# A transformer block on one core: lambda applied to a second copy of the values instead of to the outputs

## The edit

`v` holds for each head 34 columns: 16 values, a one, the 16 values times minus lambda, a one. GpSimd writes the second 16 once per batch, at step 10 of the iteration before they are used. The output matmul of the first map reads 32 columns from the head's start, that of the second map 32 columns from its column 17; both windows run into columns that nobody reads afterwards. ScalarE copies two pairs (512 columns) from `p_out` at once, without a factor, and the VectorE steps that built the factors in the set-up are gone.

```diff
+VS = 2 * (2 * DH + 1)
...
-SETUP_SILU, SETUP_SCALES, SETUP_LAM, SETUP_MASKS, SETUP_SCALE, SETUP_DONE = 3, 4, 6, 7, 13, 23
+SETUP_SILU, SETUP_SCALES, SETUP_LAM, SETUP_MASKS, SETUP_SCALE, SETUP_DONE = 3, 4, 6, 7, 9, 19
...
-        v = sb("v", [P, 2, NT, NH, VW])
+        v = sb("v", [P, 2, NT * NH * VS + 16])
...
+        v_heads = v[:, :, 0:NT * NH * VS].rearrange("p a (n k) -> p a n k", k=VS)
...
                 if g == 0:
                     wait(pe, v_ready, b)
+                    wait(pe, v_signed, b)
...
+                        at = (tile * NH + 2 * g + j // 2) * VS + j % 2 * (2 * DH + 1)
                         m = nc.tensor.matmul(p_out[32 * j:32 * j + 32, g % 2, SEQ - n:SEQ],
-                                             v[:, b.par, tile, 2 * g + j // 2, :], src,
+                                             v[:, b.par, at:at + VW], src,
                                              start=(tile == 0), stop=(tile == 1))
...
-                for k in range(2):
-                    g = 2 * q + k
-                    m = nc.scalar.activation(ot[:, q // 2, 2 * (q % 2) + k, :], p_out[:, k, :], ACT.Copy,
-                                             scale=out_scale[:, g:g + 1])
-                m.then_inc(ot_ready.sem, 1)
+                nc.scalar.copy(ot[:, q // 2, 2 * (q % 2):2 * (q % 2) + 2, :], p_out[:]).then_inc(ot_ready.sem, 1)
...
-                spread = probs[:, 1, 0:2, :].rearrange("p a k -> p (a k)")
-                step(V.memset(spread, 1.0))
-                step(V.tensor_copy(spread.rearrange("p (g j t d) -> p (g j) t d", j=2, t=2, d=VW)[:, :, 1, 0:2 * DH],
-                                   neg_lam[:].unsqueeze(2).to_broadcast([P, NH, 2 * DH])))
-                by_row = spread.rearrange("p (g k) -> p g k", g=PAIRS)
-                step(V.tensor_tensor(by_row, by_row, idf[:].unsqueeze(1).to_broadcast([P, PAIRS, P]), ALU.mult))
-                step(V.reduce_sum(out_scale[:], by_row, AX.X))
...
-            G.memset(v[:, :, :, :, 2 * DH:2 * DH + 1], 1.0).then_inc(setup_g, 1)
+            G.memset(v_heads[:, :, :, 2 * DH:VS:2 * DH + 1], 1.0).then_inc(setup_g, 1)
...
+                    if s == 10 and active(bV):
+                        if bV.c == 0:
+                            pool.wait_ge(setup_v, SETUP_SCALE)
+                        wait(pool, v_ready, bV)
+                        heads = v_heads[:, bV.par].rearrange("p (t h) k -> p t h k", t=NT)
+                        G.tensor_tensor(heads[:, :, :, 2 * DH + 1:4 * DH + 1], heads[:, :, :, 0:2 * DH],
+                                        neg_lam[:].unsqueeze(1).unsqueeze(3).to_broadcast([P, NT, NH, 2 * DH]),
+                                        ALU.mult).then_inc(v_signed.sem, 1)
```

More of the change, by code:

```diff
@@ L152, in adaln_block @@
         neg_lam = sb("neg_lam", [P, NH])
-        out_scale = sb("out_scale", [P, PAIRS])
         ct = sb("ct", [P, NB])
@@ L269, in adaln_block @@
         v_ready = ev("v_ready")
+        v_signed = ev("v_signed")
         max_ps = ev("max_ps", NBANKS)
@@ L378, in mix_free @@
                     return
-        v_view = v[:].rearrange("p a t h k -> p (a t h k)")
+        v_heads = v[:, :, 0:NT * NH * VS].rearrange("p a (n k) -> p a n k", k=VS)
+        v_view = v[:].rearrange("p a k -> p (a k)")
         rows_in = v_view[:, 0:RING * 2 * RW].rearrange("p (r t k) -> p r t k", r=RING, t=2)
@@ L1059, in body @@
                 bL, bA, bV, b1, b2, bC, bW, bR = (i.plus(d) for d in (3, 2, 1, 1, 0, -1, -2, -3))
-                if i.c == 0:
-                    act.wait_ge(setup_v, SETUP_SCALE)
                 if 0 <= i.c - 2 < 3 * WEIGHT_PARTS:
@@ L1113, in body @@
                         wait(act, pv_done, bV.plus(-2))
-                        nc.scalar.copy(v[:, bV.par, :, :, 0:2 * DH].rearrange("p t h d -> p (t h) d"),
+                        nc.scalar.copy(v_heads[:, bV.par, :, 0:2 * DH],
                                        p_mix[:, 0, :].rearrange("p (j d) -> p j d", d=2 * DH)).then_inc(v_ready.sem, 1)
@@ L1503, in body @@
             def body(i):
-                bA, b2, bC, bW, bR = (i.plus(d) for d in (2, 0, -1, -2, -3))
+                bA, bV, b2, bC, bW, bR = (i.plus(d) for d in (2, 1, 0, -1, -2, -3))
                 if i.c == -1:
```

## The computation

```python
def _L0_attn_ref(X, W_q, W_k, W_v, W_o, lambda_q1, lambda_k1, lambda_q2, lambda_k2, rms_scale):
    ...
    Q = split_heads(X @ W_q.T)          # 16 heads of 2 * 8
    K = split_heads(X @ W_k.T)
    V = split_heads(X @ W_v.T)          # 16 heads of 16
    Q1, Q2 = (Q[..., :dh], Q[..., dh:])
    K1, K2 = (K[..., :dh], K[..., dh:])
    lam = jnp.exp(jnp.sum(lambda_q1 * lambda_k1, -1)) - jnp.exp(jnp.sum(lambda_q2 * lambda_k2, -1)) + LAMBDA_INIT
    ...
    attn = jax.nn.softmax(A1, -1) - lam * jax.nn.softmax(A2, -1)
    O = jnp.einsum('bhqk,bhkd->bhqd', attn, V)
    rms = jnp.sqrt(jnp.mean(O * O, -1, keepdims=True) + EPS)
    O = O / rms * rms_scale * (1.0 - LAMBDA_INIT)
    O = O.transpose(0, 2, 1, 3).reshape(B, N, H * 2 * dh)
    return O @ W_o.T

x = L0_attn_X
h = _layernorm(x, axis=-1) * (1 + ca) + sa
x = x + ga * _L0_attn_ref(h, ...)
h = _layernorm(x, axis=-1) * (1 + cb) + sb
x = x + gb * _L0_ffn_ref(h, ...)        # routed to the best 2 of 8 experts
return x
```

## Baseline

| | |
|---|---|
| time, median of 3 runs | 1440.26 us (1437.94 to 1440.57) |
| profiled execution, its own time / span | 1440.18 / 1438.4 us |
| busy: PE, DVE, ACT, POOL | 1322.1 (92%), 1101.8 (77%), 967.6 (67%), 843.2 (59%) us |
| chain that ended last: PE, DVE, issue, POOL, ACT | 75%, 11%, 5%, 2%, 1% |
| mean granted TensorE clock | 0.963 of full speed |
| L1030, the scaled copies of p_out, 128x256 | 256 of 472 ns, 106.6 us |
| L557, an activation from PSUM, 128x512 | 142 of 598 ns |
| L884, output matmuls | 4096, 11% of the chain |

### One profiled run, no edit

How to read it: one execution, slowest core, us unless ns; L and a number is a source line. 1 busy time by engine, 2 the same in 40 slices (tenths; PEclk the granted TensorE clock), 3 DMA queues, 4 the chain that set the end, 5 groups by cost and what they waited for, 6 DMA issues and landing times.

```text
span 1438.4 us, 41325 instructions
## 1 busy us (share of the span) xinstructions
PE 1322.1 (92%) x13806; PEld 1069.3 (74%) x13807; DVE 1101.8 (77%) x2820; ACT 967.6 (67%) x2036; POOL 843.2 (59%) x1254
## 2 busy tenths in 40 slices
PE   2899999999999999999999999997299999999974
PEld 1577777777777777777777777765199999999973
DVE  6778788888888888887888888883466766666647
ACT  2477778787788778788787877875255555556530
POOL 3255676776767767676767767675423434443436
PEclk9999999999999999999999999997599999999995
DMA  5445455454455644443444434415421211111119
GB/s 137 116 108 146 116 138 140 121 155 121 138 134 131 141 111 124 121 123 101 124 125 108 126 104 121 116 50 96 68 56 50 57 51 53 51 52 53 53 53 323
DMA packets 168965, 155.09 MB, mean 108 GB/s; under 512 B 20387, under 2 KB 146217, under 8 KB 168788
## 3 DMA queue, kind: packets, MB, share of 16 engines
q1 hardware_dynamic: 148168, 124.53, 33.9%
q0 software_dynamic: 8640, 16.93, 3.9%
q10 hardware_dynamic: 11984, 11.42, 2.8%
HBM read 87.64 MB, written 66.07 MB: 107 GB/s over the span
## 4 chain that ended last, share of the span: by engine, by line
PE 75%; DVE 11%; issue 5%; DMA 3%; POOL 2%; SPq 1%; ACT 1%; DVEq 0%; POOLq 0%; ACTq 0%
PE p_out L884 11%; PE p_mix L522 9%; PE p_exp L492 7%; PE p_max L492 7%; PE p_max L833 7%; PE p_exp L861 6%; PE p_mix L900 4%; PE p_mix L894 4%; PE p_max L841 3%; DVE mx L1245 3%; PE p_max L835 3%; PE p_exp L867 3%; PE p_max L844 3%; DVE mx L1248 2%; PE p_mix L988 2%
## 5 line engine op out<-in xcount | busy, mean ns | idle before, releaser
L1040 ACT ACTIVATE probs<-p_exp 128x512 f32<-128x512 f32 x768 | 447.7, 603 | 134.3 <-PE p_exp L861 117.3
L1485 POOL TENSOR_SCALAR_AFFINE_SELECT probs<-probs 128x256 f32<-128x256 f32 (+1 forms) x768 | 366.7, 486 | 275.2 <-ACT probs L1040 260.9
L1245 DVE TENSOR_REDUCE mx<-p_max 128x2 f32<-128x512 f32 x512 | 351.1, 687 | 137.1 <-PE p_max L835 135.9
L669 POOL DMA_INDIRECT pair_out<-probs,v x142 | 140.3, 988 | 217.1 <-ACT probs L566 193.4
L884 PE MATMUL p_out<-probs,v 128*32 128x256 f32 (+1 forms) x4096 | 221.1, 333 | 15.1 <-POOL probs L1485 8.1
L833 PE MATMUL p_max<-kt,qt 96*128 96x256 bf16 x1024 | 198.1, 274 | 22.0 <-DMA kt<-k_parts 11.2
L861 PE MATMUL p_exp<-qt,kt 100*128 100x256 bf16 x1024 | 195.5, 272 | 0.0
L884 PEld LDWEIGHTS p_out<-probs,v 128*32 128x32 f32 x4096 | 112.4, 109 | 86.1 <-POOL probs L1485 24.6
L1248 DVE TENSOR_REDUCE mx<-p_max 128x4 f32<-128x512 f32 x256 | 172.8, 675 | 0.6 <-PE p_max L844 0.5
L1495 POOL DMA_INDIRECT rows_sorted<-h,idx x128 | 132.5, 1035 | 40.9 <-issue 19.1
L557 ACT ACTIVATE ot<-p_exp 128x512 f32<-128x512 f32 x142 | 85.0, 598 | 83.7 <-PE p_exp L492 79.4
(11 more groups left out here) (168 smaller groups left out, 2775.5 us busy)
## 6 DMA issues: line engine op xcount, KB each, us to landing
qt<-q_parts SPq DMA_DIRECT2D x64, 384.0 KB
q_parts<-part_h SPq DMA_DIRECT2D x96, 128.0 KB, 2.0
kt<-k_parts SPq DMA_DIRECT2D x128, 96.0 KB
v<-rows_sorted SPq DMA_DIRECT2D x71, 130.0 KB, 2.2
q_parts<-part_m SPq DMA_DIRECT2D x64, 128.0 KB, 2.0
kt<-k_parts SPq DMA_DIRECT2D x128, 64.0 KB
kt<-pair_out SPq DMA_DIRECT2D x16, 512.0 KB, 10.0
mods<-mod_rows SPq DMA_DIRECT2D x32, 192.0 KB
```

Source lines behind the costliest of these rows:

```text
L669: nc.gpsimd.indirect_dma_start(pair_out, bass.IndirectOffsetOnAxis(rows_in[:, j.slot, t, DIM:DIM + 1].bitcast(U32), 0), rows_out[:, j.slot ...
L1040: nc.scalar.activation(probs[:, g % 2, k, :], p_exp[:, k, :], ACT.Exp, scale=SCALE).then_inc(exp_done.sem, 1)
L1245: m = V.reduce_max(mx[:, w, 1, :, h8:h8 + 1].rearrange("p t o -> p (t o)"), p_max[:, bank, :].rearrange("p (t k) -> p t k", t=2), AX.X, ne ...
L1485: G.affine_select(out=blocks, in_=blocks, compare_op=ALU.is_ge, fill=zero, base=0, pattern=[[0, 2 if k < 2 else 4], [1, P]], channel_multi ...
```

## Forecast, written ahead of the run

TensorE was taken to bound the kernel, about 29.7 us per batch, except about 7 us through VectorE's row maxima. 1440.3 - 3.5 (set-up) + 9.6 (multiplication) gave about 1446 us, range 1432 to 1456.

## Timing with the edit

Change in run time: -0.27%.

The changed kernel takes 1435.37 us (median of 7 runs, 1433.84 to 1435.91), the kernel before 1440.26 us beside it (7 runs). The ratio is 0.9973, with a 95% interval of 0.9964 to 0.9983. It is faster by 4.9 us by the medians and by 3.9 us (2.4 to 5.2) by the ratio, where a loss of 6 us was forecast. The profiled execution took 1433.84 us, its span is 1432.1 us, 6.3 us under that of before.

The account below looks back on a forecast made before the run.

Parts of the forecast that it names:

- The set-up: In the set-up four VectorE steps go, with TensorE waiting behind them; the first maximum can start at about 31: minus 3.5 us.
- The multiplication: GpSimd's added multiplication delays a small VectorE operation 0.8 us against 0.48 idle: about 0.3 us lost per batch, 9.6 over 32.
- ScalarE is 1% of the chain, so I give this nothing.: ScalarE's output copies: two of 0.47 us become one of about 0.60, some 0.3 us four times a batch, counted as nothing.
- The other side, "VectorE isn't held up, or the batches absorb it": In the batches the multiplication costs nothing; only the set-up's gain and a little from ScalarE stay, about 1436 us.
- The assumption on the weights: At the matmuls, whose number and size stay: weights starting at odd columns were assumed to load as fast.
- The row on which the prediction rested: Timeline row: a small VectorE SBUF operation of 0.17 us took 4.52 beside a 3.51 us memset, read as standing still.

## Afterwards

### Why the prediction was wrong

The main cause of the measured outcome: in each steady batch the shorter ScalarE copies give TensorE 0.30 us, which GpSimd's multiplication takes back through VectorE, so that the set-up's saving is kept, and with it about 1.4 us that the copies save in the first four batches. Batches are timed here by the copy of the values, which ScalarE makes once per batch. With only the copies changed a batch took 29.33 us instead of 29.64; in the changed kernel without the multiplication it took 29.33 too, and with it 29.64 again. With the four set-up steps put back, the changed kernel was as slow as the kernel before (ratio 0.9998, interval 0.9987 to 1.0009, against 0.9973 for the change).

- **The set-up: right.** The forecast was 3.5 us from four VectorE steps that TensorE waited behind. Taken out of the kernel before alone they gave 2.4 us (0.9 to 4.0), and about 4.3 us by the starts in the trace. The change gains 0.25% over itself with these steps put back, some 3.6 us, but the two ratios come from different chips, and by the trace 2.2 us of the distance are eight batches of 29.91 us. The first row maximum started at 31.80 us instead of 34.57, where about 31 was forecast. So 3.5 us lies within what was measured, but the runs fix this term only to between 1 and 5 us.
- **The multiplication: right in mechanism, and in size partly by luck.** The forecast was 0.3 us per batch, 9.6 us in all, since VectorE's small operations stand still while GpSimd works. An operation of 0.17 us took 0.65 beside the multiplication. Without the multiplication a batch took 29.33 instead of 29.64 us; one step earlier, away from these operations, it cost nothing (1423.22 us, ratio 0.9910). But the 0.3 us was 0.8 us of delay less 0.48 us of idle time, and neither term was so. The operations before the next maximum came 0.55 us late, not 0.8. The slack there had shrunk, as TensorE itself came earlier with the shorter copies: the maximum could start 5.87 us after the copy of the values without the multiplication and started at 6.03 with it, 0.16 us lost. In the kernel before it started at 6.04, so with the old copies most of this delay might have fitted into the idle time; no run has the multiplication with the old copies. Another 0.15 us was lost at a later conversion (0.33 instead of 0.17 us), which a mask of GpSimd now met. Comparing the ratios of the change and of the change without multiplication gives 0.9973 - 0.9913 = 0.6% or 8.6 us, against 9.6 forecast.
- **The step that failed: "ScalarE is 1% of the chain, so I give this nothing."** The copies alone gave 11.5 us (ratio 0.9920, interval 0.9907 to 0.9934), where the prediction put nothing. ScalarE itself does not appear because the wait is short and comes as "issue": in the chain of the kernel before, 0.10 us of issue stands before the output matmuls at 606.18. Twice per batch TensorE reaches the outputs 0.15 us before the two copies (0.83 us together) have freed their banks; one copy takes 0.58 us and frees them in time. Two waits of 0.15 us in the steady batches and about 1.4 us in the first four make the missing term: 0.30 x 27 + 1.4 = 9.5 us by the trace, at the edge of the interval of the 11.5 us, and what the runs with and without the shorter copies at the same mean granted clock of 0.968 differ by. The multiplication costs nothing in those first four batches: with it and without it the starts there moved alike. With the missing term the sum is 1440.3 - 3.5 + 9.6 - 0.30 x 27 - 1.4, about 1436.9, and with the multiplication's cost counted in the 27 steady batches alone (8.1 instead of 9.6 us) 1435.4. That this meets 1435.37 so closely is chance, as the terms are not known to 1 us.
- **The other side, "VectorE isn't held up, or the batches absorb it", about 1436 us: right number, wrong reason.** VectorE was held up, and it cost 0.31 us per batch; without the multiplication the ratio was 0.9913 instead of 0.9973.
- **The assumption on the weights: right.** Weight loads from odd start columns took 109 ns, as before.

On VectorE standing still the Trainium skill, page "SBUF — State Buffer", section "Who interferes with whom", says that VectorE and GpSimd share a port pair which one of them holds for a whole instruction while the other is blocked, that `tensor_scalar`, `copy` and `cast` can take it, and that `tensor_reduce` on trn2 never does. The traces agree: `tensor_scalar` took 0.65 instead of 0.17 us and a cast 0.33 instead of 0.17 beside GpSimd's work, and a reduction with its input in SBUF kept its 0.68 us.

On the copies the page "ScalarE: Activation LUTs" of the Trainium skill, section "What ACT_TABLE_LOAD costs", gives an activation 186 ns plus 0.833 ns per column, and 93 ns more with a pointer operand. An estimate by that page is 492 ns for a scaled copy of 256 columns and 613 for a plain one of 512; the traces have 472 and 581, so they agree within 6%.

What stays open is why a few batches of the change with the set-up steps put back lost 0.27 us more, and none did with the change itself in its profiled execution. The trace shows which operation stood, not what decides whether a mask or VectorE goes first. The row on which the prediction rested is also a case of two GpSimd instructions in a row: the small operation of 4.52 us began at 20.88 and ended at 25.40 us, beside an addition of 1.15 us from 20.77 and the memset of 3.51 us from 21.86, and not beside the memset alone.

### What to carry to other kernels

An engine's share of the chain does not bound what a change on it is worth: look where the bottleneck engine waits for its release, also for gaps of 0.1 to 0.2 us that come as "issue", and multiply by the number of batches. Work moved to an engine with slack has to be placed as well as counted: the same 1.06 us multiplication cost 0.31 us per batch at one step and nothing one step earlier, where no small VectorE operation met it. When a change has several parts and moves the time little, compare the period of the steady part and the start apart; equal periods can hide a gain and a loss of the same size. When a part is put back or taken out to find its worth, look at the period as well: here eight long batches came with it.

### What the runs showed that was not expected

- Cost and gain in the steady batch cancelled to within 0.01 us (29.64 before and after), though each was 0.3 us.
- A second multiplication of 1.05 us added 0.59 us per batch and not its whole length. Two of VectorE's small operations passed between the two, and the next maximum came 0.76 us later than with one; the later conversion, held to 0.33 us with one multiplication, took 0.17 us with two.
- VectorE's operations slip in between two GpSimd instructions or not by small shifts: the same operation took 0.16 us in one batch and 0.43 in another of the same execution.
- What follows the last copy of the values, mostly the stage of the experts, is the same program in all kernels but for the output copies of the last batches, and took 476.7 to 482.2 us. In the 110 us after that copy the mean granted TensorE clock was 0.72 of full speed in the profiled executions of the kernel before and of the change (482.2 us both), and 0.77 with one copy and with the set-up steps put back (476.7 and 476.8 us). Differences of whole spans between two traces hold this, the starts of the copies of the values do not.
